# The last stage's first four products: ACT copies them out of PSUM, Pool adds them to y

### What does this kernel compute?

```python
def _L0_rec_ref(x, W1, b1, W2, b2):        # x (1024, 24, 1024), W1 (1024, 24), W2 (1024, 1024), all float32
    h = jax.nn.sigmoid(jnp.einsum('bts,st->bs', x, W1) + b1)
    return h @ W2.T + b2
```

### Which lines change?

The first half's four products of the last stage no longer go from `pbank` to `y` by DVE. ACT copies each into half of a slot of `nat` whose part Pool has used up (`move_out`), and Pool adds the four to `y` after its last part. PE now waits for ACT's copies (`part_moved`) before it fills those banks again, and SyncE waits for Pool's adds (`pool_added`) before it stores those four. On ACT the copies stand before the sigmoid by whose last unit the product is due.

```diff
+        part_moved = sem("part_moved")
+        pool_added = sem("pool_added")
...
+        MOVED = OH * CUT
+        MOVES = len(parts) - pools[LAST]
+
+        def moved_to(n):
+
+            return nat[:, (MOVES + n // HALF) % NATS, n % HALF, :]
...
                 j, cols = out_half(n)
-                sp.wait_ge(y_added, added_at[LAST] + n + 1)
+                if n < MOVED:
+                    sp.wait_ge(pool_added, n + 1)
+                else:
+                    sp.wait_ge(y_added, added_at[LAST] + n - MOVED + 1)
                 sp.dma_start(out_v[:, JT + j, cols], y[:, j, cols]).then_inc(stored, 16)
...
                 elif c == 0 and k == 0:
 
-                    pe.wait_ge(y_added, added_at[LAST] + OH * CUT + n - 3)
+                    pe.wait_ge(part_moved, MOVED + n - 3)
...
-                    if back >= 0 and fate[back] != "keep":
+                    if back == LAST:
+                        pe.wait_ge(part_moved, at + 1)
+                    elif back >= 0 and fate[back] != "keep":
                         pe.wait_ge(y_added, added_at[back] + at + 1)
...
                     for g in range(outs_due(u - 2), outs_due(u - 1)):
-                        if fate[g // OUTS] != "keep":
+                        if g // OUTS != LAST and fate[g // OUTS] != "keep":
                             add_out(g // OUTS, g % OUTS, pbank[g % 2])
 
-            rest = range(outs_due(UNITS - 2), OUTS * LAST + OH * CUT)
-            if NARROW:
-                for g in rest:
-                    add_out(LAST, g - OUTS * LAST, pbank[g % 2])
             for piece in lows.get(UNITS, ()):
                 low_part(*piece)
-            if NARROW == 0:
-                for g in rest:
-                    add_out(LAST, g - OUTS * LAST, pbank[g % 2])
...
+            def move_out(n):
+
+                if n % HALF == 0:
+                    act.wait_ge(nat_added, sums_made(MOVES + n // HALF + 1))
+                act.wait_ge(out_summed, OUTS * LAST + n + 1)
+                nc.scalar.copy(moved_to(n), pbank[n % 2][:, :]).then_inc(part_moved, 1)
...
                             if fate[g // OUTS] == "keep":
                                 keep_out(g // OUTS, g % OUTS)
+                            elif g // OUTS == LAST:
+                                move_out(g % OUTS)
                         kept = outs
                         if i > 0:
                             act.wait_ge(out_summed, OUTS * (i - 1) + OH * (row + n))
                         sigmoid(i, p)
+            for g in range(kept, OUTS * LAST + MOVED):
+                move_out(g - OUTS * LAST)
...
+            for n in range(MOVED):
+                j, cols = out_half(n)
+                pool.wait_ge(part_moved, n + 1)
+                pool.wait_ge(part_kept, kept_at[LAST - 1] + n + 1)
+                nc.gpsimd.tensor_tensor(y[:, j, cols], moved_to(n), y[:, j, cols], ALU.add).then_inc(pool_added, 1)
```

### What does the profiler show before the change?

How to read it: one execution, slowest core, us unless ns; L and a number is a source line. 1 busy time by engine, 2 the same in 40 slices (tenths; PEclk the granted TensorE clock), 3 DMA queues, 4 the chain that set the end, 5 groups by cost and what they waited for, 6 DMA issues and landing times.

```text
span 305.9 us, 4863 instructions
## 1 busy us (share of the span) xinstructions
PE 256.8 (84%) x1689; PEld 217.5 (71%) x1689; DVE 245.9 (80%) x464; ACT 57.0 (19%) x99; POOL 240.0 (78%) x109
## 2 busy tenths in 40 slices
PE   0819788897198989999779879997999989799995
PEld 0719688886184778888558668786888868688784
DVE  0305989999598968878999879997998989699953
ACT  4203313422026100110070000030150010310030
POOL 3599999206799999999992999989993997989400
PEclk9966959999689999999999999999999999799999
DMA  7999999999999999999999999999999999998103
GB/s 231 393 387 386 386 387 386 386 387 385 387 387 387 385 386 386 386 387 386 387 386 385 392 391 392 392 384 387 386 385 404 387 387 386 386 387 302 44 34 137
DMA packets 56411, 109.47 MB, mean 358 GB/s; under 512 B 3642, under 2 KB 3650, under 8 KB 56388
## 3 DMA queue, kind: packets, MB, share of 16 engines
q1 hardware_dynamic: 55792, 107.06, 95.4%
q10 hardware_dynamic: 596, 2.11, 1.7%
HBM read 104.97 MB, written 4.19 MB: 357 GB/s over the span
## 4 chain that ended last, share of the span: by engine, by line
POOL 43%; PE 22%; issue 18%; DMA 15%; SPq 1%; DVE 0%; POOLq 0%
POOL nat L672 23%; POOL nat L664 20%; DMA ring<-in_r_x 11%; PE xbank L363 10%; PE pbank L462 8%; DMA nat<-in_r_x 4%; PE pbank L415 2%; PE xbank L415 2%; SPq L324 0%; PE pbank L452 0%; DVE y L530 0%; SPq L333 0%; SPq L330 0%; SPq L304 0%; POOLq L663 0%
## 5 line engine op out<-in xcount | busy, mean ns | idle before, releaser
L499 DVE SCALAR_TENSOR_TENSOR acc<-xbank,w,acc 128x256 f32<-128x256 f32 (+1 forms) x360 | 196.8, 595 | 33.9 <-PE xbank L363 30.3
L363 PE MATMUL xbank<-ident,ring 128*128 128x128 f32 x1104 | 176.1, 282 | 36.1 <-DMA ring<-in_r_x 32.3
L363 PEld LDWEIGHTS xbank<-ident,ring 128*128 128x128 f32 x1104 | 139.7, 145 | 67.8 <-DVE acc L499 22.7
L664 POOL TENSOR_TENSOR nat<-nat,w1all 128x1024 f32<-128x1024 f32 x54 | 128.1, 2378 | 37.3 <-DMA nat<-in_r_x 34.1
L672 POOL TENSOR_TENSOR nat<-nat 128x1024 f32<-128x1024 f32 x46 | 109.3, 2377 | 3.6
L462 PE MATMUL pbank<-w_hi,h_hi 128*128 128x512 f32 x112 | 51.8, 462 | 0.2
L462 PE MATMUL pbank<-w_lo,h_hi 128*128 128x512 f32 x112 | 49.8, 445 | 0.0
L462 PE MATMUL pbank<-w_hi,h_lo 128*128 128x512 f32 x112 | 46.5, 461 | 0.0
L612 ACT ACTIVATE h_hi<-acc,b1col 128x256 fp32r<-128x256 f32 (+1 forms) x24 | 13.7, 572 | 77.4 <-DVE acc L499 77.4
L599 ACT COPY y<-pbank 128x512 f32<-128x512 f32 x16 | 9.4, 586 | 81.8 <-PE pbank L462 81.8
L462 PEld LDWEIGHTS pbank<-w_hi,h_hi 128*128 128x128 f32 x112 | 21.4, 191 | 1.3 <-ACT h_hi L612 1.1
(11 more groups left out here) (35 smaller groups left out, 91.7 us busy)
## 6 DMA issues: line engine op xcount, KB each, us to landing
ring<-in_r_x SPq DMA_DIRECT2D x44, 1024.0 KB, 12.9
nat<-in_r_x SPq DMA_DIRECT2D x54, 512.0 KB, 11.9
ring<-in_r_x SPq DMA_DIRECT2D x50, 512.0 KB, 11.8
y<-in_L_rec_W SPq DMA_DIRECT2D x2, 2048.0 KB, 10.7
out_y<-y ACTq DMA_DIRECT2D x4, 512.0 KB, 6.3
out_y<-y SPq DMA_DIRECT2D x8, 256.0 KB, 2.1
w<-in_L_rec_W SPq DMA_DIRECT2D x1, 96.0 KB, 2.4
nat<-in_L_rec_b ACTq DMA_DIRECT2D x3, 4.0 KB
```

The source lines that it names most:

```text
L363: mm = pe.transpose(xbank[xbank_of(u)][:, a * P:(a + 1) * P], tile, ident[:, :])
L499: nc.vector.scalar_tensor_tensor(out=total, in0=bank, scalar=weight, in1=total, op0=ALU.mult, op1=ALU.add).then_inc(unit_added, 1)
L664: nc.gpsimd.tensor_tensor(slot, slot, row, ALU.mult).then_inc(nat_weighed, 1)
```

### How long did it take before?

| what | before |
|---|---|
| time, median of 3 runs (range) | 307.17 us (306.24 to 307.28) |
| time of the profiled execution, and its span | 307.7 us, 305.9 us |
| PE busy | 256.8 us (84%) |
| DVE busy | 245.9 us (80%) |
| POOL busy | 240.0 us (78%) |
| ACT busy | 57.0 us (19%) |

### Faster or slower?

The edit cost 0.62% of the run time.

| what | before | after |
|---|---|---|
| time, median (range) | 306.44 us (306.24 to 307.28, 6 executions) | 308.64 us (308.20 to 308.74, 6 executions) |
| ratio, 95% interval | | 1.0062 (1.0048 to 1.0077) |
| profiled execution: time, span | 307.7, 305.9 us | 308.65, 306.6 us |
| POOL busy | 240.0 us | 245.1 us |
| DVE busy | 245.9 us | 245.0 us |

A forecast was written before the change was run, and what follows sets the result against it. The prediction took PE to bound the kernel's end, with DVE pacing the transposes just before. A 0.9 us stall less 0.1 us gained gave +0.8 us: 307.9 us, between 306.9 and 308.7, with chance 0.12 of over 0.5% slower.

The forecast's parts named there:

- The tail is bound by PE and has no slack, so a stall moves the end by its own length: At the kernel's end, tail matmuls follow each other at 0.23 us without a gap; a 0.9 us PE stall moves everything behind.
- ACT's fourth copy comes too late, at 292.4 us, and costs 0.9 us: Before the tail's fourth matmul: product 3's copy frees its bank at 293.0 us, wanted at about 292.15; PE stalls 0.9 us.
- The lighter DVE gives back 0.1 us: Ahead of the tail: four adds of about 0.6 us leave DVE, few on the path; only 0.1 us is gained.
- DVE sets the pace of the transposes ahead of the tail: Just before the tail, transposes come back to one of three banks at DVE's pace; PE's unit takes 0.45 us, DVE's 0.41.
- Pool's adds and the late stores cost nothing: Pool's adds, 1.2 us each, run from 286.2 us, the last to 294.3, its store far ahead of the end; no cost.
- The sum, +0.8 us: Whole kernel: 0.9 us of PE stall less 0.1 us gained from DVE makes it 0.8 us slower.

### Why was the prediction right in direction and cause, and short in size?

The main cause of the loss is one wait, worth 0.9 of the 1.7 to 1.9 us. The tail is the row of matmuls at the end that makes the second half's four products. TensorE's (PE's) fourth tail matmul needs the PSUM bank of product 3, the last of the four products that the change moves, and ACT empties it late, because its copy stands in program order behind an activation that waits for DVE. In the trace of the changed kernel TensorE stood idle for 0.61 us in front of that matmul, which started at 292.88 us; with only this copy put in front of the waiting activation the idle time was gone. From the first tail matmul to the start of DVE's last add (us, from the traces; another trace of the kernel before has 291.49 to 302.69, 11.20 us):

| kernel | first tail matmul | last add | between | idle of PE |
|---|---|---|---|---|
| before | 291.34 | 302.56 | 11.22 | none |
| changed | 291.32 | 303.43 | 12.11 | 0.61 |
| changed, second trace | 290.91 | 303.01 | 12.10 | 0.61 |
| first three products moved | 291.05 | 302.25 | 11.20 | none |
| only the fourth moved | 290.01 | 302.12 | 12.11 | 0.61 |
| all moved, fourth copy before the blocked activation | 289.96 | 301.16 | 11.20 | none |
| all moved, fourth copy one chunk later | 290.13 | 303.33 | 13.20 | 1.72 |

Point by point:

- *The tail is bound by PE and has no slack, so a stall moves the end by its own length.* Right. With the fourth copy one chunk later the idle time grew by 1.11 us and the stretch by 1.09 us.
- *ACT's fourth copy comes too late, at 292.4 us, and costs 0.9 us.* Right in cause and size: the copy started at 292.25, DVE's subtraction to `h_lo` ahead of it at 291.38 where 291.55 was forecast (the whole tail lay 0.17 us earlier than in the trace forecast from), and the stretch grew by 12.11 - 11.22 = 0.89 us. The 0.61 us that the trace calls idle is less. It is counted from the third matmul's end at 292.27 us, while in an unbroken row the fourth starts 0.23 us behind the start of the third, about 0.17 us before that end; and the next one started 0.33 us behind the fourth, 0.10 us more than in an unbroken row. The Trainium skill, PSUM — Partial Sum Buffer, Engine vs sequencer instructions, says that the queues of ScalarE, VectorE and GpSimdE are strictly first in, first out. The trace agrees, with ACT idle for 0.83 us in front of the activation while product 3 lay ready behind it.
- *The lighter DVE gives back 0.1 us.* Wrong, it gave nothing. From the landing of the last of x that PE waited for to the first tail matmul it was 28.07 us before (263.27 to 291.34) and 28.07 us after (263.25 to 291.32), and with the first three products moved the time was 0.9991 (0.9974 to 1.0008) of that before. The step that failed is that DVE sets the pace of the transposes ahead of the tail: in the trace of the kernel before the chain of work that ended last is PE's, apart from 0.02 us, from 264 us up to DVE's last add, and PE was busy for 14.98 of the 15 us from 276 to 291. DVE took what was removed as idle time in between: from 276 us up to the tail it waited for PE four times, 0.8 us in all, where it had waited once for 0.20 us. In all four traces whose clock stayed at full PE did wait once in this stretch, for 0.28 to 0.35 us at about 286 us, but for Pool's last part of the stage, which a lighter DVE doesn't bring forward either.
- *Pool's adds and the late stores cost nothing.* Right to within 0.3 us. Pool added three products from 285.89 in 3.76 us and the fourth from 292.90 in 1.29 us, which ends 9 us before DVE's last add. With all four moved and only the fourth copy put in front of the blocked activation the kernel took 306.55 us, a ratio of 0.9991 (0.9975 to 1.0008) to the kernel before; but the executions of each kernel fall in a short and a long group of times (the last point), and group by group its medians are 0.3 us (short) and 0.0 us (long) above those of the kernel before.
- *The sum, +0.8 us.* Too small against the 1.9 us (0.62%) and 1.7 us (0.55%) of the two comparisons, and so the chance of 0.12 for over 0.5% slower was too low. Two terms were missing beside the 0.9 us.
- *The first missing term, about 0.2 us.* Time less span, what the measured time has beyond the profiled span, rose from 1.81 us (35 executions of the kernel before) to 2.04 and 1.99 us (6 each of the changed kernel). It was 1.90 us with three products moved, 2.00 us with only the fourth, and 2.03 us with all four moved and the fourth copy in front of the blocked activation. So it does not hang on the stall; what it is stays open. Together with the 0.9 us it makes about the 0.9 to 1.2 us by which the kernel with only the fourth product moved stood above the kernel before in either group of its executions.
- *The second, about 0.7 us: the groups themselves.* The kernel before runs at 305.9 to 306.7 or at 307.0 to 308.0 us, with medians 1.1 us apart. In the two comparisons 4 of 6 and 8 of 11 of its executions were short ones, of the changed kernel 0 of 6 and 1 of 6; the difference in the shares, times 1.1 us, is 0.7 and 0.6 us. The three terms add up to 1.8 and 1.7 us. Ahead of the change the changed kernel's program is the same as in the kernels with other places for the copy, of which 8 of 12 and 3 of 6 executions were short. Over all other kernels 57 of 104 were, and at that rate one or none of twelve would come up about once in a thousand times if executions fall independently of each other. So chance alone is a poor reading; that the change shifts the share is the other, but no run shows by what.

That the median of 308.64 us lies within the range up to 308.7 us owes something to luck. The prediction's reference, 307.17 us from three executions, happened to be a value of the long group, and from there +0.8 us gave 307.9 us, while the long executions of the changed kernel lie mostly at 308.2 to 308.7. From 306.44 us, the median of six executions of the kernel before in the first comparison, the same sum would have given 307.2 us, and a range as wide would have ended at 308.0.

### What carries over to other kernels?

Before work is moved to an engine that is mostly idle, look at where it lands in that engine's program order: ACT was busy for only 19% of the span, and the copy still came 0.9 us late, since the instruction ahead of it waited for another engine. Whatever frees a bank for the bound engine goes in front of the first instruction that can block; put there, the same copy made no stall, and the loss of 1.7 to 1.9 us shrank to 0.3 us or less. And DVE time taken away where another engine sets the pace turns into idle time; three of four adds removed changed nothing here.

### What did the runs show of the hardware?

The two groups of times part at one place well ahead of the change. In the long executions traced (two of the kernel before, and one each of the changed kernel and of that with three products moved) the mean granted clock from 265 to 276 us was 0.87 to 0.91, and in three short ones (only the fourth moved, and all moved with the fourth copy before the blocked activation or one chunk later) it was 1.00. Just before, PE stands idle for 1.9 to 2.0 us as x has not landed. In a trace of the kernel before the clock was at 0.53 from 264 to 266 us and at 0.50 from 266 to 267, which is 1.2 GHz, and in the short ones it stayed at 2.4 GHz behind the same wait of 1.94 us. From PE's first instruction behind this wait to the first tail matmul it was 27.90 to 27.94 us in the long ones and 26.71 to 26.75 us at full clock, 1.2 us less. The half clock costs more than that, by an estimate from the same traces 1.5 us: only where the clock stayed at full did PE come early enough to wait, at about 286 us, for Pool's last part, as here with the fourth copy before the blocked activation:

```profile
285.87 0.63 PE L377 MATMUL xbank<-ident,nat 128*128 128x128 f32 x4 [0.31 <-POOL nat L692]
```

The Trainium skill, TensorE: Matmul & The Clock Gate, What's actually happening, says that a gate sets the array's clock by how busy it has recently been, and that the slow stretch at a kernel's start differs between runs of the same kernel. The traces agree with the first as far as they go, the half clock coming behind an idle stretch, and show such a difference in the middle of a kernel too: the same wait is followed by the half clock in some executions and not in others.

The clock is not all that parts the times. One execution of the changed kernel had the full clock there and was still late (308.07 us), with its first tail matmul at 290.91: PE had no instruction from 263 to 264 us and got its last x later.
